# Four edits in a two-layer transformer kernel: arm order of a branch, place of a sum over counts, engine of a bias addition, accumulator of one expert

**Trace summary.** The page is one execution under the profiler, slowest core; times in us unless marked ns, Lnnn a source line. Parts: engine busy times, 40 slices in busy tenths (PEclk is TensorE's granted clock), DMA queues, the critical chain, the costliest instruction groups (busy, mean ns, idle before and its releaser), DMA issues.

```text
span 603.5 us, 8748 instructions; the slowest of 8 cores (596.7 to 603.5 us)
## 1 busy us (share of the span) xinstructions
PE 564.6 (94%) x3180; PEld 355.0 (59%) x3180; DVE 374.9 (62%) x683; ACT 337.1 (56%) x508; POOL 265.9 (44%) x220
## 2 busy tenths in 40 slices
PE   6899999999999799999989899999999988899996
PEld 6544455555545455444546445457667676788885
DVE  4557846784678356867673865894734366645455
ACT  4356655666575445546543456767466565546652
POOL 3156743674366245364201012405333444556663
PEclk8799999999999899899987799999999998989999
DMA  7209530000000000000000000000000000000000
GB/s 181 63 2 264 173 89 1 1 18 0 2 2 1 5 1 2 0 1 2 0 2 1 1 1 0 2 1 1 1 1 1 2 0 1 9 10 2 1 0 18
DMA packets 11027, 12.98 MB, mean 22 GB/s; under 512 B 1345, under 2 KB 8802, under 8 KB 10978
## 3 DMA queue, kind: packets, MB, share of 16 engines
q1 hardware_dynamic: 10978, 12.34, 7.3%
HBM read 11.79 MB, written 0.55 MB: 20 GB/s over the span
## 4 chain that ended last, share of the span: by engine, by line
PE 64%; DVE 17%; issue 8%; ACT 6%; POOL 2%; DMA 1%; SPq 0%; POOLq 0%; ACTq 0%; DVEq 0%
PE ring L1310 39%; PE O L1310 12%; PE Y L1310 9%; DVE nm L1183 3%; DVE nm L1056 3%; PE Y L1406 2%; ACT nrm L827 2%; DVE st L1028 1%; DMA Pt<-wqkv 1%; POOL rstd L731 1%; ACT th L949 1%; DVE acc L1280 1%; DVE th L1258 1%; DVE qk L1050 1%; PE ring L1581 1%
## 5 line engine op out<-in xcount | busy, mean ns | idle before, releaser
L787 POOL TENSOR_TENSOR hs<-hs,th 128x512 f32<-128x512 f32 x64 | 93.3, 1458 | 103.0 <-DVE th L1258 102.9
L1310 PE MATMUL O<-Pt,V 128*64 128x512 f32 (+1 forms) x512 | 105.9, 629 | 0.0
L855 ACT ACTIVATE Pt<-ring 128x1024 f32<-128x1024 f32 x64 | 65.4, 1023 | 61.5 <-PE ring L1310 60.1
L1258 DVE SCALAR_TENSOR_TENSOR th<-th,ring 128x512 f32<-128x512 f32 x64 | 44.0, 687 | 83.4 <-ACT th L949 83.3
L1056 DVE TENSOR_REDUCE nm<-ring 128x2 f32<-128x1024 f32 x64 | 75.3, 1220 | 31.3 <-PE ring L1310 31.1
L1310 PE MATMUL ring<-qk 64*128 64x512 f32 x512 | 83.8, 436 | 6.4 <-DVE qk L1050 3.2
L918 ACT ACTIVATE Pt<-ring 128x1024 f32<-128x1024 f32 x64 | 65.1, 1024 | 43.5 <-PE ring L1310 43.3
L1183 DVE TENSOR_REDUCE nm<-ring 128x2 f32<-128x1024 f32 x64 | 76.0, 1220 | 20.8 <-PE ring L1310 20.6
L745 POOL TENSOR_TENSOR PS<-PS,Pt 128x1024 f32<-128x1024 f32 x32 | 76.3, 2385 | 16.3 <-ACT Pt L855 15.3
L1310 PEld LDWEIGHTS ring<-qk 64*128 64x128 f32 x512 | 44.3, 189 | 54.0 <-issue 29.7
L946 ACT ACTIVATE hs<-ring 128x512 f32<-128x512 f32 x64 | 38.2, 597 | 67.2 <-PE ring L1310 67.2
(11 more groups left out here) (194 smaller groups left out, 793.1 us busy)
## 6 DMA issues: line engine op xcount, KB each, us to landing
wgu<-wgu SPq DMA_DIRECT2D x8, 512.0 KB, 9.7
wd<-wd SPq DMA_DIRECT2D x8, 256.0 KB, 10.1
biasd<-tabx SPq DMA_DIRECT2D x1, 2048.0 KB, 10.8
xin<-x SPq DMA_DIRECT2D x4, 256.0 KB, 2.7
Pt<-wqkv SPq DMA_DIRECT2D x1, 768.0 KB, 7.3
Pt<-wmod SPq DMA_DIRECT2D x2, 256.0 KB, 5.0
out<-acc SPq DMA_DIRECT2D x4, 128.0 KB, 1.8
wgate<-wmod SPq DMA_DIRECT2D x2, 128.0 KB, 7.2
```

Of the source, the lines that this page charges most:

```text
L787: pool.tensor_tensor(hs[:, turn(ph, n), :], hs[:, turn(ph, n), :], th[:, n % 2, :], ALU.mult).then_inc(hs_up.sem, 1)
L855: act.activation(Pt[:, jc, :, :], unit(ph, "sc0", p, jc)[:, :, :], EXP, scale=SCALE0).then_inc(p0_up.sem, 1)
L1258: dve.scalar_tensor_tensor(th[:, n % 2, :], th[:, n % 2, :], 1.0, unit(ph, "gu", n)[:, 0, :], ALU.add, ALU.mult).then_inc(gs_up.sem, 1)
L1310: return pe.matmul(o, lhsT, rhs, start=start, stop=stop, **k)
```

**Timings so far.**

- median of 3 runs: 603.55 us (602.13 to 604.08)
- the profiled execution, its own time: 605.24 us
- its span, slowest core (core 3): 603.5 us (all cores 596.7 to 603.5)
- mean granted TensorE clock, core 3: 0.963 of full
- busy: PE, PEld, DVE, ACT, POOL: 94%, 59%, 62%, 56%, 44%
- chain that ended last, by engine: PE 64%, DVE 17%, issue 8%, ACT 6%, POOL 2%, DMA 1%

**Task.**

```python
# x: 16 batches x 512 tokens x 128 features, f32; two layers
h = layernorm(x) * (1 + ca) + sa
x = x + ga * attention0(h)                 # 8 heads of 64, softmax, Wout, bout
h = layernorm(x) * (1 + cb) + sb
x = x + gb * ffn0(h)
h = layernorm(x) * (1 + ca1) + sa1         # layer 1
x = x + ga1 * attention1(h)                # 16 heads of 8, relative bias, layernorm
h = layernorm(x) * (1 + cb1) + sb1
x = x + gb1 * ffn1(h)

def ffn0(x):                               # one expert per token, capacity 100 over ALL tokens
    hs = x.reshape(-1, 128)
    best = argmax(softmax(hs @ w_gate))
    mask = one_hot(best, 8)
    locations = cumsum(mask, axis=0) - 1   # counts run over all earlier batches
    mask = mask * (locations < 100)
    ...
    expert_out = dispatched @ w_expert + b_expert
    return combine @ expert_out            # gate * expert_out for the tokens that are kept, else 0

def ffn1(x):                               # dense mixture of 8 experts, hidden size 512
    h = silu(x @ w_gate[e]) * (x @ w_up[e])
    return sum over e of cw[e] * (h @ w_down[e])
```

**Modification.**

- The branch tests `< 1` where it tested `> 0`: the short arm now stands first in each engine's program and the long arm behind it. SyncE's last wait, for the stores, stands after both arms.
- The step `full` (a matmul that sums the counts over partitions, from which DVE makes the flag) is at (3, 0) of its batch where it was at (2, 1).
- The expert's bias was a matmul of one row of ones into the product (4 more matmuls for each own batch). Now POOL multiplies gate and bias and adds that to the gated product on 128x512; DVE's update of x waits for POOL.
- In the mixture of layer 1, the first own batch's last expert is accumulated in O, not Y, and the waits go with it: neither it nor the second batch's expert 0 waits for the expert directly before it.
- The split mixture weights `ws` lie in the memory of `w0`, the layer 0 weights.

```diff
@@ after0
         between = {(1, 0): [("out0",), ("ln", 1)], (1, 1): [("lnb", 1)], (1, 2): [("ht", 1)], (1, 3): chosen,
-                   (2, 0): [("pos",)] if k >= first else [], (2, 1): [("full",)] if k == EARLY - 1 else []}
+                   (2, 0): [("pos",)] if k >= first else [], (3, 0): [("full",)] if k == EARLY - 1 else []}
...
-        be = sb("be", [1, D])
+        be = sb("be", [P, D])
...
-        ws = sb("ws", [P, 2, 2, 2, FF // 2], F32R)
-
+
+        ws = (w0[:, :, :].rearrange("p a n -> p (a n)")[:, 0:4 * FF]
+              .rearrange("p (a b k m) -> p a b k m", a=2, b=2, k=2))
...
+        gbe = hs[:, 2, 3 * P:4 * P]
...
@@ run
-            with eng.If(eng.value_load(flag[0:1, 0:1], min_val=0, max_val=1) > 0):
-                walk(LONG, LONG.steps[JOINED:])
+            with eng.If(eng.value_load(flag[0:1, 0:1], min_val=0, max_val=1) < 1):
+                walk(SHORT, SHORT.steps[JOINED:])
             with eng.Else():
                 for c, n in zip(chains, counts):
                     c.n = n
-                walk(SHORT, SHORT.steps[JOINED:])
+                walk(LONG, LONG.steps[JOINED:])
...
-            return O[:, :].rearrange("p (c d) -> p c d", c=NC) if ph.last and e % 2 else Y
+            return O[:, :].rearrange("p (c d) -> p c d", c=NC) if e % 2 and (ph.last or e == E1 - 1) else Y
...
@@ SyncE
-                    if ph.last:
-                        sp.wait_ge(stored.sem, 16 + 32 * OWN)
 
             run(sp, {"init": init, "expert": expert, "load": load, "down": down})
+            sp.wait_ge(stored.sem, 16 + 32 * OWN)
...
@@ GpSimd
+            def gate0(ph):
+
+                if ph.first:
+                    pool.wait_ge(s_small, 160)
+                pool.tensor_tensor(gbe, gates[:, ph.par, 1, :], be[:, :], ALU.mult).then_inc(pool_a.sem, pool_a.add())
+                pool.wait_ge(pool_a.sem, pool_a.n)
+                pool.wait_ge(y0_up.sem, y0_up.at(ph.path, ph.k))
+                pool.tensor_tensor(nrm[:, :, :], nrm[:, :, :], gbe.unsqueeze(1).broadcast_to([P, NC, D]), ALU.add
+                                   ).then_inc(yb_up.sem, 1)
...
@@ VectorE, pos
-                dve.wait_ge(y0_up.sem, y0_up.at(ph.path, t))
+                dve.wait_ge(yb_up.sem, yb_up.at(ph.path, t))
...
@@ TensorE, gate0
                 for c in range(NC):
-                    mm(u[:, 1, c * P:(c + 1) * P], ones[0:1, :], be[0:1, :], stop=False)
-                    i = mm(u[:, 1, c * P:(c + 1) * P], h32[:, c * P:(c + 1) * P], we[:, :], start=False)
+                    i = mm(u[:, 1, c * P:(c + 1) * P], h32[:, c * P:(c + 1) * P], we[:, :])
                 i.then_inc(gate0_ps.sem, 1)
...
@@ TensorE, down
-                if fc == 0 and ph.last and e == 1:
-                    pe.wait_ge(ot1_up.sem, ot1_up.at(ph.path, f, 2 * G - 2))
+                if fc == 0 and ph.first and e == E1 - 1:
+                    pe.wait_ge(ot1_up.sem, ot1_up.at(ph.path, ph.path.last, 2 * G - 2))
                 elif fc == 0:
-                    pe.wait_ge(acc_up.sem, acc_up.at(ph.path, f, e - 2 if ph.last and e else e - 1))
+                    pe.wait_ge(acc_up.sem, acc_up.at(ph.path, f, e - 2 if ph.last else e - 1))
```

More of the change, by code:

```diff
@@ L520, in build_program @@
         g1_up = signal("g1_up", 1, 0)
+        yb_up = signal("yb_up", 1, 0)
         xb_up = signal("xb_up", 1, 0)
@@ L645, in init @@
                                      (wg[:, :], wg0), (valid[:, :], counted.partition_broadcast(P)), (we[:, :], we0),
-                                     (be[:, :], be0), (gam[:, :], gamma.partition_broadcast(P)),
+                                     (be[:, :], be0.partition_broadcast(P)), (gam[:, :], gamma.partition_broadcast(P)),
                                      (bet[:, :], beta.partition_broadcast(P)),
@@ L791, in _ @@
             run(pool, {"scb": scb_step, "xp": xp, "ln": ln,
-                    "sum0": sum0, "v1": v1,
+                    "sum0": sum0, "gate0": gate0, "v1": v1,
                        "tv": tv_step, "proj1": proj1, "post1": post1, "gu": gu},
@@ L1649 @@
         "we0": a(L0_ffn_w_expert),
-        "be0": a(np.asarray(L0_ffn_b_expert).reshape(1, D)),
+        "be0": a(L0_ffn_b_expert),
         "wqk1": a(np.stack([np.asarray(L1_attn_Wq).T, np.asarray(L1_attn_Wk).T], axis=1)),
```

**Outcome.** Run time went down by 1.3%.

The kernel got faster: 596.84 us median (594.22 lowest, 6 runs) beside 604.6 for the kernel before, a ratio of 0.9869 with a 95% interval of 0.9837 to 0.9901, so 6 to 10 us of 605. The 603.55 us ahead of the change were the median of the first three of the six runs before. The profiled execution took 596.34 us, its slowest core (core 2) 594.6, its granted clock 0.974.

What follows compares the result with a forecast made beforehand. TensorE was taken to bound the kernel, busy 94% of the span with 64% of the chain of waits. Terms 0.8 + 0.5 + 3.5 + 2.2 - 1.5 = 5.5 us less than 603.55; forecast 598.2 us, range 595.3 to 602.2.

Steps and rivals of the forecast that it cites:

- The bias matmuls: Expert products of the two own batches: taking these matmuls off TensorE saves 1.6 and 1.9 us, 3.5 us in the sum.
- POOL's addition: Expert products: about 1.5 us of POOL work falls into its 11.09 us of idle time, at no cost.
- The branch: Between DVE's split of qk and TensorE's first short-arm work: 0.8 us of jump over the long arm goes.
- The later sum over counts: Moved to where the side buffer is free anyway, it may spare TensorE's wait for a copy, 0.5 us.
- The mixture: Layer 1 mixture, first to second own batch: both TensorE waits go, counted as 2.2 us, not the whole 4.7.
- the last expert: First own batch's last expert in the mixture: TensorE's wait of 0.76 us goes, counted as 0.8 us.
- the passage to the second batch: Second batch's first expert in the mixture: TensorE's wait of 1.87 us goes, counted as 1.4 us as DVE delays the gating.
- The jump at the end: Every engine jumps over the long arm after its last work; SyncE's hidden behind stores, DVE's perhaps partly: 1.5 us lost.

**Why the prediction came out in its range, and which of its steps failed.**

The forecast was 598.2 us with 595.3 to 602.2 (603.55 less the sum of 5.5 is 598.05); 596.84 was measured. The main cause of the gain is shown: with the bias alone moved from TensorE to POOL the kernel took 599.41 us beside 605.22, a ratio of 0.9884, and with the same number of bias matmuls left on TensorE but over 128 rows, not one, it took 600.38, a ratio of 0.9917. So the bias gained because one-row matmuls went from TensorE's stream. The order of the arms (0.9928 alone) and the mixture's accumulator (0.9933 alone) follow, and the moved sum over counts takes some back. The sum of 5.5 us was too small, its terms miss in both directions, and two of them stood on a wrong reading.

- *The bias matmuls cost 1.6 and 1.9 us, from their recorded durations.* Right mechanism, size too small. The stretches around the expert products shrank by 3.7 and 3.9 us; 1.7 to 2.6 came back behind the first, where low clock now begins 16 to 18 us from the start of the stretch and not 6 to 7, and 0.5 behind the second. A duration is not a matmul's share of the queue: one-row matmuls between 128-row ones started 0.42 us apart, against 0.22 where the bias was added by the same number of 128-row matmuls, and with them the granted clock fell to half in all eight cores. With 128 rows, four bias matmuls cost 0.9 us a batch, so about 3 us of each batch's loss were due to the single row, not to the addition. In two cores of the kernel with the arms exchanged alone, the first batch's one-row matmuls brought no low clock, and they cost 1.4 us more than those of 128 rows: about half of the 3 us is the rhythm and the rest the clock. The Trainium skill, page "TensorE: Matmul & The Clock Gate", section "LDWEIGHTS (loading the stationary operand)", has a load of few rows take as long as a full one. The trace agrees for the load itself, 0.29 us for a pair with one row and 0.30 with 128; the cost lies in the distance of the starts.
- *POOL's addition is hidden.* Right: it ended 1.1 us ahead of its reader in the first batch and 2.5 in the second, in every core.
- *The branch costs 0.8 us, the gap behind VectorE's split.* Wrong size, by misreading who ended the wait. TensorE's taken branch took 4.03 us, the one that falls through 0.085, and the matmuls behind it did not need that split of qk: in the kernel after they start ahead of it. With the arms exchanged alone the branch gave 4.4 us, of which 2.7 to 3.0 were the stall and the rest a stretch of low clock that had followed the stall in six of eight cores. The Trainium skill, page "Runtime: NRT & Kernel Launch", section "Instruction fetch mechanics", says that a taken branch to code outside the fetched window stalls for a DMA fetch. The trace agrees: seven packets of instructions around the branch before, at most one with the arms exchanged.
- *The later sum over counts saves 0.5 us, as the side buffer is free at its new place.* Wrong sign. It took 1.1 us out of one head pair and put 2.3 into the next: the side buffer is not free there, it holds the next batch's gates, and TensorE waited 1.46 us for it where it had waited 0.78. Put back, with all else as after, the two pairs took 28.1 us against 29.2.
- *The mixture gives 2.2 us, 0.8 at the last expert and 1.4 at the passage to the second batch.* The waits were right and went, the sizes not. The last expert gave 0.25. The passage gave 1.5 us in the two cores that had no low clock there (6.65 to 5.15) and 3.1 in the other six (8.25 to 5.15), where the wait had been followed by a stretch of low clock; the time of the slowest core has the larger. The prediction had seen the slow matmuls behind the wait and left them out of the sum, since VectorE would hold up the next gating. It does, by 0.6 us, but TensorE does not wait for it, and no core of the kernel with the accumulator alone changed has low clock there. In return the last 23 gatings of the kernel after took 52.6 us against 52.1, in the kernels whose mixture weights lie in the layer 0 weights' memory; that cause is by exclusion and not shown.
- *The jump at the end costs 1.5 us.* The size was near, 1.9 us, the mechanism not. I had SyncE's jump hidden behind the stores and VectorE's in part exposed. With the long arm first for SyncE alone, so that it does not jump, the end took 5.9 us, and just as long in the kernel after with the counts put back, where SyncE does jump, against 4.3 before and 6.3 after. What ends last is the last store, whose last part landed after 3.8 us in the median instead of 1.8, while the engines that jump fetch code beside it; that the fetches hold it is inferred.

So the branch was underestimated by 3.6 us, the bias by 1 to 2 and the mixture by about 1, and the counts overestimated by 1.7. That the time fell into the range is in part luck: these errors cancel in part. What stays open is why the clock falls with one-row matmuls, and whether the parts add up: the ratios of the single parts, 0.9884, 0.9933 and 0.9928, give 0.975, and with the 1.2 us of the counts, the last gatings' 0.5 and the 0.3 by which the end is longer, about 0.978, below the 0.9837 to 0.9901 of the whole. But each of the three is known only to within 0.4 to 0.5%, and together that covers the difference. Low clock that one part removes the next can't remove again may be a reason as well; no run isolates it.

**What to carry to other kernels.**

Put the arm of a branch that is taken first in the program, and look at what the jump over the other arm fetches at the end, beside the last store. Price a matmul in a stream by the distance of the starts and by the granted clock behind it, not by its duration: a bias by one-row matmuls cost several times what 128-row ones did here (3.7 to 3.9 us a batch against 0.9). Where the matmul stays, widening it to 128 rows brought as much as moving it to an idle engine: the mean span of a core was 594.7 us with the one and 594.9 with the other, against 600.2. A step moved to where its engine is free must also find its buffer free; ask who read it last and when that reader's queue comes to it.

**What the runs showed of the hardware that was not expected.**

- Alternating one-row and 128-row matmuls (128x128, two passes each) start 0.42 us apart at full clock, 128-row ones 0.22; the full-row neighbours are slowed as well.
- In the kernel before, the granted clock fell to half in the stage with one-row matmuls in eight of eight cores, in both batches, and in none when the rows were 128. With the one-row matmuls kept and the arms exchanged alone it did so in six of eight cores in the first batch; in the other two the stage took 8.2 us at full clock, against 6.8 with 128 rows.
- A taken branch took TensorE 3.5 to 4.0 us, but ScalarE, VectorE and POOL 0.05 to 0.07 us in the record for the same branch.
- Beside code fetches of 8 to 16 KB, about 14 of the 16 parts of a 128 KB store landed as ever and the last up to 2.2 us later.
